# A selective-scan kernel: the readout moved to accumulating DMAs, VectorE's scan work cut into chunks of 512 columns

## The chip, the core and the metric

The kernel runs on one core of a Trainium2 chip, in one launch. Its engines are TensorE (PE; PEld is its weight load), VectorE (DVE), ScalarE (ACT), GpSimd (POOL) and SyncE (SP), each with an instruction stream of its own, held together by semaphores. The metric is the device time in microseconds (us).

## What is computed

One layer on `x` of shape (2, 128, 64, 256), all in float32. First a Mamba block on sequences of 128 time steps, with its result normalised and added to `x`; then a router and eight small experts, added again. The part that the change is about is the selective scan: 512 channels, 16 states each.

```python
def step(h, inps):
    dt_t, B_t, C_t, u_t = inps
    dA = jnp.exp(dt_t[..., None] * A)
    h = h * dA + dt_t[..., None] * B_t[:, None, :] * u_t[..., None]
    y = jnp.einsum('bds,bs->bd', h, C_t)
    return (h, y)
xs = (dt.transpose(1, 0, 2), Bm.transpose(1, 0, 2), Cm.transpose(1, 0, 2), u.transpose(1, 0, 2))
_, ys = lax.scan(step, h0, xs)
y = ys.transpose(1, 0, 2) + u * D_param
y = y * jax.nn.silu(z)
```

## The kernel before

The 64 columns `n` of `x` are worked on two at a time: 32 groups of 2 batches x 2 columns x 128 time steps = 512 positions (`G`). A group goes through four stages in four successive calls of `body(k, ...)`: `project` for group k+1, `scan` for group k, `mix` for group k-1, `experts` for group k-2. Each engine has its own `body`, in which the instructions of the four stages are interleaved by hand over 16 steps `s`, one for each state. So one step holds one state's scan beside pieces of the other stages.

For one state, a tile holds 128 channels on the partitions and four chunks of 512 positions (`DC` = 4, so 2048 columns). The scan of state `s` is:

- ACT, `decay` (L474): `da` = exp(dt x A), for the step after.
- PE, `broadcast_b` (L246) and `broadcast_c` (L254): a selection matmul spreads the row of B, or of C, over all 128 partitions into the PSUM banks `b_ps` and `c_ps`.
- DVE, `drive` (L712): `dbu_ps` = `dtu` x `b_ps`; then `step` (L722), the scan `h = h x da + dbu_ps` into `hbuf`. Each works on one half, that is two chunks or 1024 columns; a state has two halves.
- The readout `h x C`, added to `yacc`. For odd states DVE multiplies (`read_out`, L731); for even states ACT copies the row of C out of PSUM (`copy_c`, L565) and POOL multiplies (`gather`, L853). POOL adds the product to `yacc` for all states (`gather`, L861).

The buffers are handed on by counts: the scan of state s+2 may overwrite `hbuf[s % 2]` once the readout of state s is added (`y_added`). DVE's other work in these steps is `weigh` (L679, the experts' weighted sum), `convolve` (L697), `compensate` (L740), `discretise` (L768) and `low_rows` (L736). POOL's other work in a group is nine passes over a tile of 1024 columns (L873, L878, L882, L885, L891, L895) and three times `scale_and_bias` (L833 to L840). SP issues three transfers of 512 KB a group.

Of the kernel before, what the change touches and what calls it, by code (L numbers as in the profile page):

```python
# [20 lines left out]
F32 = mybir.dt.float32  # L21
# [11 lines left out]
G = TILES * T  # L33
# [18 lines left out]
def build(nc, x, w_in, w_out, w_x, w_dt, wr, w1, w2, wo, bo, vecs, rows, sel, ident, out):  # L52
    ctx = ExitStack()
    with ctx:
# [6 lines left out]
        def sem(name):  # L61
# [8 lines left out]
        c_s = sb("c_s", [P, G])  # L70
# [8 lines left out]
        a_neg = sb("a_neg", [P, DC, DS])  # L79
# [31 lines left out]
        b_ps = ps("b_ps", [P, G])  # L111
        c_ps = ps("c_ps", [P, G])
# [85 lines left out]
        def _(sp):  # L198
# [41 lines left out]
        def _(pe):  # L240
            def broadcast_b(k, par, s):
                if s == 0:
                    pe.wait_ge(rows_ready, k + 1)
                if not (first(k, 1) and s == 0):
                    pe.wait_ge(dbu_done, 2 * (DS * k + s))
                pe.matmul(b_ps[:, :], sel_r[:, s:s + 1].to_broadcast([P, P]), rows_r[par][:, :],  # L246
                          start=True, stop=True).then_inc(b_ready, 1)

            def broadcast_c(k, par, s):
                if s % 2 == 1:  # L250
                    pe.wait_ge(c_copied, DS // 2 * k + (s + 1) // 2)
                elif not (first(k, 1) and s == 0):
                    pe.wait_ge(hc_done, DS * k + s)
# [63 lines left out]
            def body(k, par, project=False, scan=False, mix=False, experts=False):  # L317
# [101 lines left out]
                for s in range(DS):  # L419
# [3 lines left out]
                    if scan:  # L423
                        broadcast_c(k, par, s)
# [553 lines left out]
```

## Time and profile before

| | us |
|---|---|
| median of 3 runs (5408.42 to 5411.77) | 5409.7 |
| the profiled execution | 5409.4 |
| its span in the trace | 5407.6 |

| engine | busy us | share of the span |
|---|---|---|
| DVE | 4976.4 | 92% |
| POOL | 4545.4 | 84% |
| PE | 4335.9 | 80% |
| ACT | 3672.7 | 68% |

The span is the part of an execution that the trace covers; 1.8 us lie outside it. Times that follow are from this one execution. "Busy" counts an engine as busy while an instruction of its own runs; waits for semaphores and DMA issues are not in it. "DVE 153.98" in a stretch of 160 us means 153.98 us of work in it.

### The profile page before, as it was taken

To read this page: it belongs to the slowest core of one execution; us is meant where nothing else is said; L and a number is where in the kernel's file an instruction comes from. 1 tells how busy PE (TensorE), PEld (TensorE's weight loads), DVE (VectorE), ACT (ScalarE), POOL (GpSimd) and SP (SyncE) were. 2 spreads that over 40 slices of the span, in tenths; PEclk is the share of its full clock that TensorE was granted. 3 is DMA by queue.
4 is the path that set the end of the run, shared out by engine and by line. 5 is a ranking of instruction groups with operands and counts; after the bars stand their busy time and mean duration, and the time that the engine had idled before them with its cause. 6 is when DMAs were issued, how large, how long until landed. Compare 5 with 4: busy or idle time off the path is not lost.

```text
span 5407.6 us, 52096 instructions
## 1 busy us (share of the span) xinstructions
PE 4335.9 (80%) x13696; PEld 2519.0 (47%) x13696; DVE 4976.4 (92%) x3754; ACT 3672.7 (68%) x6658; POOL 4545.4 (84%) x2232
## 2 busy tenths in 40 slices
PE   3358888888888788888888888788888888888789
PEld 1124444444444444544444444444444454445455
DVE  4999999999999999999999999999999999999961
ACT  4566766777666777676777676777676677676653
POOL 3888888988888998888998888898888998888960
PEclk6579999999999999999999999999999999999999
DMA  2000000000000000000000000000000000000000
GB/s 80 4 8 0 12 12 13 12 13 4 8 13 12 13 12 8 5 12 13 12 13 8 4 13 12 13 12 8 5 12 13 12 13 8 4 12 8 8 8 8
DMA packets 31160, 62.88 MB, mean 12 GB/s; under 512 B 5152, under 2 KB 5424, under 8 KB 30320
## 3 DMA queue, kind: packets, MB, share of 16 engines
q1 hardware_dynamic: 30832, 59.09, 3.3%
q8 instruction: 135, 2.21, 0.2%
q14 instruction: 193, 1.58, 0.1%
HBM read 42.31 MB, written 16.78 MB: 11 GB/s over the span
## 4 chain that ended last, share of the span: by engine, by line
POOL 24%; DVE 24%; issue 24%; PE 16%; ACT 11%; DVEq 1%; POOLq 0%; SPq 0%; ACTq 0%; DMA 0%
POOL yacc L861 12%; DVE hbuf L722 11%; POOL hbuf L853 10%; DVE dbu_ps L712 7%; PE f_ps L259 6%; DVE dtu L697 3%; ACT da L474 3%; PE r_ps L312 3%; PE r_ps L301 2%; PE f_ps L293 2%; ACT dtu L602 1%; DVE dtu L768 1%; PE b_ps L246 1%; ACT h L514 1%; ACT o_n L506 1%
## 5 line engine op out<-in xcount | busy, mean ns | idle before, releaser
L861 POOL TENSOR_TENSOR yacc<-yacc,hbuf 128x1024 f32<-128x1024 f32 x1024 | 2531.8, 2479 | 401.4 <-DVE hbuf L731 345.4
L722 DVE TENSOR_TENSOR_SCAN hbuf<-da,dbu_ps 128x1024 f32<-128x1024 f32 x1024 | 2338.0, 2283 | 59.4 <-ACT da L474 3.7
L474 ACT ACTIVATE da<-dt,a_neg 128x508 f32<-128x508 f32 x2048 | 1348.2, 710 | 16.3 <-issue 9.8
L853 POOL TENSOR_TENSOR hbuf<-hbuf,c_s 128x1024 f32<-128x1024 f32 x512 | 1211.5, 2366 | 149.5 <-ACT c_s L565 149.5
L712 DVE TENSOR_TENSOR dbu_ps<-dtu,b_ps 128x1024 f32<-128x1024 f32 x1024 | 1251.9, 1223 | 89.8 <-PE b_ps L246 69.0
L514 ACT ACTIVATE h<-f_ps,bn 128x512 f32<-128x512 f32 x1024 | 789.6, 771 | 722.4 <-PE f_ps L259 722.0
L293 PE MATMUL f_ps<-wo_s,h 128*128 128x256 f32 x4096 | 1057.6, 387 | 0.9 <-ACT h L514 0.9
L259 PE MATMUL f_ps<-h,w_s 128*128 128x512 f32 x2048 | 1038.6, 633 | 0.0
L259 PE MATMUL f_ps<-t_t,w_s 128*128 128x512 f32 x2048 | 955.7, 598 | 0.0
L293 PEld LDWEIGHTS f_ps<-wo_s,h 128*128 128x128 f32 x4096 | 752.7, 194 | 165.3 <-issue 71.8
L312 PE MATMUL r_ps<-x_t,w_in_s 128*128 128x512 f32 x1024 | 563.0, 677 | 188.6 <-DVE dtu L697 174.4
L731 DVE TENSOR_TENSOR hbuf<-hbuf,c_ps 128x1024 f32<-128x1024 f32 x512 | 621.9, 1215 | 45.2 <-PE c_ps L254 44.4
L254 PE MATMUL c_ps<-rows_r,sel_r 128*128 128x512 f32 x512 | 397.7, 777 | 244.1 <-DVE hbuf L731 244.1
L259 PEld LDWEIGHTS f_ps<-h,w_s 128*128 128x128 f32 x2048 | 406.5, 208 | 391.3 <-issue 378.4
L259 PEld LDWEIGHTS f_ps<-t_t,w_s 128*128 128x128 f32 x2048 | 388.7, 191 | 377.4 <-issue 365.5
L246 PE MATMUL b_ps<-rows_r,sel_r 128*128 128x512 f32 x512 | 283.8, 554 | 332.6 <-DVE dbu_ps L712 331.5
L679 DVE SCALAR_TENSOR_TENSOR t_acc<-f_ps,wgt,t_acc 128x512 f32<-128x512 f32 x512 | 373.2, 729 | 153.8 <-PE f_ps L294 153.8
L545 ACT ACTIVATE dtu<-r_ps,vec 128x512 f32<-128x512 f32 x128 | 88.0, 687 | 605.4 <-PE r_ps L312 605.4
L294 PE MATMUL f_ps<-bo_s,sel_r 128*128 128x256 f32 x1024 | 489.3, 478 | 0.0
L312 PEld LDWEIGHTS r_ps<-x_t,w_in_s 128*128 128x128 f32 x1024 | 199.2, 206 | 430.2 <-DVE dtu L697 223.0
L246 PEld LDWEIGHTS b_ps<-rows_r,sel_r 128*128 128x128 f32 x512 | 102.8, 201 | 540.5 <-DVE dbu_ps L712 512.1
L697 DVE SCALAR_TENSOR_TENSOR dtu<-r_ps,vec,dtu 128x508 f32<-128x508 f32 (+2 forms) x384 | 280.1, 729 | 28.7 <-ACT dtu L545 25.4
(90 smaller groups left out, 4275.6 us busy)
## 6 DMA issues: line engine op xcount, KB each, us to landing
x_in<-in_x SPq DMA_DIRECT2D x32, 512.0 KB, 3.4
t_acc<-in_x SPq DMA_DIRECT2D x32, 512.0 KB, 3.5
out_y<-t_acc SPq DMA_DIRECT2D x32, 512.0 KB, 2.7
w_s<-in_w SPq DMA_DIRECT2D x2, 2048.0 KB, 10.0
wo_s<-in_wo SPq DMA_DIRECT2D x1, 2048.0 KB, 16.6
w_in_s<-in_w_in SPq DMA_DIRECT2D x1, 1024.0 KB
w_out_s<-in_w_out SPq DMA_DIRECT2D x1, 512.0 KB
row<-in_rows SPq DMA_DIRECT2D x1, 260.0 KB
```

The source lines that it names most:

```text
L259: mm = pe.matmul(bank[:, :], w[:, e, c, half * P:(half + 1) * P], act[:, c, :], start=(c == 0), stop=(c == KC - 1))
L293: pe.matmul(out, h2[:, c, tile * P:(tile + 1) * P], wo_s[:, e, c, :], start=(c == 0), stop=False)
L294: mm = pe.matmul(out, sel_r[:, e:e + 1].to_broadcast([P, P]), bo_s[:, :], start=False, stop=True)
L312: mm = pe.matmul(bank, w_in_s[:, c, col:col + P], xt[:, c, :], start=(c == 0), stop=(c == KC - 1))
L474: ins = act.activation(by_time(da[s % 2][:, d, :], 1), by_time(dt[par][:, d, :], 1), ACT.Exp, scale=a_neg[:, d, s:s + 1])
L514: act.activation(h[:, half, :], bank(half)[:, :], ACT.Relu, scale=bn[:, layer, 0, e, half:half + 1], bias=bn[:, layer, 1, e, half:half + 1 ...
L697: dve.scalar_tensor_tensor(out=uv[:, :, back:T], in0=bank[:, :, 0:T - back], scalar=vec[:, col:col + 1], in1=uv[:, :, back:T], op0=ALU.mul ...
L712: dve.tensor_tensor(dbu_ps[:, :, :], dtu[par][:, part, :], spread(b_ps, part), ALU.mult).then_inc(dbu_done, 1)
L722: dve.tensor_tensor_scan(hf, df, dbu_ps[:, :, :].rearrange("p c t -> p (c t)"), 0.0, ALU.mult, ALU.add).then_inc(scan_done, 1)
L731: dve.tensor_tensor(hh, hh, spread(c_ps, two(half)), ALU.mult).then_inc(hc_done, 1)
L853: pool.tensor_tensor(h, h, c, ALU.mult).then_inc(hp_done, 1)
L861: pool.tensor_tensor(y, y, h, ALU.add).then_inc(y_added, 1)
```

## The change

C no longer goes through PE, ACT and `c_ps`: ACT copies the rows of B and C out of PSUM once a group (`bc_row`), SP stores the C rows to a scratch tensor in HBM (`c_hbm`), and for each state SP loads one row back, spread over 128 partitions, into one of two buffers `c_s`. POOL multiplies `h x C` for all states (`product`, 1024 columns) and DVE for none. The addition to `yacc` is done by a DMA that POOL issues and that accumulates into its destination (`add`). The bank that `c_ps` had becomes a second `b_ps`. DVE's drives and scans work on one chunk of 512 columns each: two drives, then their two scans. One tile, `a_neg`, is put into the place of its source.

```diff
-        c_s = sb("c_s", [P, G])
+        c_s = [sb(f"c_s{i}", [P, G]) for i in range(2)]
+        bc_row = sb("bc_row", [2 * DS, G])
+        c_hbm = nc.dram_tensor("c_hbm", (2, DS, G), F32, kind="Internal").ap()
...
-        b_ps = ps("b_ps", [P, G])
-        c_ps = ps("c_ps", [P, G])
+        b_ps = [ps(f"b_ps{i}", [P, G]) for i in range(2)]
...
+                def load_c(g, side, s):
+                    if not (first(g, 1) and s < 2):
+                        sp.wait_ge(hp_done, 2 * (DS * g + s - 1))
+                    sp.dma_start(c_s[s % 2][:, :], c_hbm[side, s:s + 1, :].to_broadcast([P, G])
+                                 ).then_inc(c_loaded[s % 2], 16)
+
+                for s in range(DS):
+                    if scan and s < DS - 1:
+                        load_c(k, par, s + 1)
...
+                    if project and s == 7:
+                        sp.wait_ge(c_row, p + 1)
+                        sp.dma_start(c_hbm[1 - par, :, :], bc_row[DS:2 * DS, :]).then_inc(c_stored, 16)
+                    if project and s == DS - 1:
+                        sp.wait_ge(c_stored, 16 * (p + 1))
+                        load_c(k + 1, 1 - par, 0)
...
-                if not (first(k, 1) and s == 0):
-                    pe.wait_ge(dbu_done, 2 * (DS * k + s))
-                pe.matmul(b_ps[:, :], sel_r[:, s:s + 1].to_broadcast([P, P]), rows_r[par][:, :],
+                if not (first(k, 1) and s < 2):
+                    pe.wait_ge(dbu_done, DC * (DS * k + s - 1))
+                pe.matmul(b_ps[s % 2][:, :], sel_r[:, s:s + 1].to_broadcast([P, P]), rows_r[par][:, :],
                           start=True, stop=True).then_inc(b_ready, 1)
-
-            def broadcast_c(k, par, s):
...
-                def copy_c(s):
...
                         act.copy(rows_r[1 - par][:, :], r_ps[:, :]).then_inc(hi_ready, 1)
+                        if not first(k, 0):
+                            act.wait_ge(c_stored, 16 * p)
+                        act.copy(bc_row[:, :], r_ps[0:2 * DS, :]).then_inc(c_row, 1)
...
-                def drive(s, half):
...
+                    if not (first(k, 1) and s == 0 and c < 2):
+                        dve.wait_ge(scan_done, DC * (DS * k + s) + c - 1)
+                    dve.tensor_tensor(dbu_ps[:, c % 2, :], dtu[par][:, c, :], b_ps[s % 2][:, :],
                                       ALU.mult).then_inc(dbu_done, 1)
 
-                def step(s, half):
+                def step(s, c):
                     i = DS * k + s
...
+                    if c % 2 == 0:
+                        if not (first(k, 1) and s < 2):
+                            dve.wait_ge(y_moved[c // 2], 16 * (i - 1))
+                        dve.wait_ge(exp_done, 2 * i + 1 + c // 2)
+                    dve.wait_ge(dbu_done, DC * i + c + 1)
+                    dve.tensor_tensor_scan(hbuf[s % 2][:, c, :], da[s % 2][:, c, :], dbu_ps[:, c % 2, :], 0.0,
                                            ALU.mult, ALU.add).then_inc(scan_done, 1)
 
-                def read_out(g, s, half):
...
+                def advance(s, half):
+                    for c in (2 * half, 2 * half + 1):
+                        drive(s, c)
+                    for c in (2 * half, 2 * half + 1):
+                        step(s, c)
 
                 def low_rows():
                     lo = rows_r[1 - par][HALF:P, :]
+                    dve.wait_ge(c_row, p + 1)
                     dve.wait_ge(hi_ready, p + 1)
...
-                def gather(g, into, s, half):
...
+                def product(g, s, half):
+                    i, h = DS * g + s, hbuf[s % 2][:, two(half), :]
+                    if half == 0:
+                        pool.wait_ge(c_loaded[s % 2], 8 * DS * g + 16 * (s // 2 + 1))
+                    pool.wait_ge(scan_done, DC * i + 2 * half + 2)
+                    c = c_s[s % 2][:, :].unsqueeze(1).to_broadcast([P, 2, G])
+                    pool.tensor_tensor(h, h, c, ALU.mult).then_inc(hp_done, 1)
+
+                def may_add(g, s, half):
+                    i = DS * g + s
+                    pool.wait_ge(hp_done, 2 * i + 1 + half)
                     if s == 0 and half == 0:
                         pool.wait_ge(skip_ready, g + 1)
                     if s > 0:
+                        pool.wait_ge(y_moved[half], 16 * i)
+
+                def add(into, s, half):
+                    y, h = into[:, two(half), :], hbuf[s % 2][:, two(half), :]
+                    pool.dma_start(y, h, accum_op=ALU.add).then_inc(y_moved[half], 16)
 
                 for s in range(DS):
                     half = s % 2
...
+                    if scan and s > 0:
+                        may_add(k, s - 1, 0)
+                        product(k, s - 1, 1)
+                        add(yacc[par], s - 1, 0)
...
-                    if scan:
-                        gather(k, yacc[par], s, 0)
+                    if scan and s > 0:
+                        may_add(k, s - 1, 1)
+                        product(k, s, 0)
+                        add(yacc[par], s - 1, 1)
+                    elif scan and not mix:
+                        product(k, 0, 0)
```

At the turn of a group (step 0 of `mix`) POOL does the same for the last state of the group before, with a tiny addition into `half_bn` between its two adds, and `gated` waits for the adds to land.

How the instructions stand shows at three places. The first is VectorE in step 5, behind the last `convolve`, before:

```order
L697 SCALAR_TENSOR_TENSOR dtu<-r_ps,vec,dtu 128x4x125
L712 TENSOR_TENSOR dbu_ps<-dtu,b_ps 128x1024
L722 SCALAR_TENSOR_TENSOR hbuf<-da,dbu_ps 128x1024
L712 TENSOR_TENSOR dbu_ps<-dtu,b_ps 128x1024
L731 TENSOR_TENSOR hbuf<-hbuf,c_ps 128x1024
L722 SCALAR_TENSOR_TENSOR hbuf<-da,dbu_ps 128x1024
```

and now (L713 is the drive, L723 the scan, "x2" two in a row):

```order
L699 SCALAR_TENSOR_TENSOR dtu<-r_ps,vec,dtu 128x4x125
L713 TENSOR_TENSOR dbu_ps<-dtu,b_ps 128x512 x2
L723 SCALAR_TENSOR_TENSOR hbuf<-da,dbu_ps 128x512 x2
L713 TENSOR_TENSOR dbu_ps<-dtu,b_ps 128x512 x2
L723 SCALAR_TENSOR_TENSOR hbuf<-da,dbu_ps 128x512 x2
```

A drive and its scan no longer stand next to each other, and the readout's product is gone from this engine.

The second is POOL around step 4 of `mix` (L878, then L881: the residual plus beta), before:

```order
L853 TENSOR_TENSOR hbuf<-hbuf,c_s 128x1024
L861 TENSOR_TENSOR yacc<-yacc,hbuf 128x1024
L853 TENSOR_TENSOR hbuf<-hbuf,c_s 128x1024
L861 TENSOR_TENSOR yacc<-yacc,hbuf 128x1024 x3
L878 TENSOR_TENSOR t_acc<-t_acc,row 128x1024
```

and now:

```order
L843 TENSOR_TENSOR hbuf<-hbuf,c_s 128x1024
L855 DMA yacc<-hbuf 128x1024
L843 TENSOR_TENSOR hbuf<-hbuf,c_s 128x1024
L855 DMA yacc<-hbuf 128x1024
L881 TENSOR_TENSOR t_acc<-t_acc,row 128x1024
L843 TENSOR_TENSOR hbuf<-hbuf,c_s 128x1024
L855 DMA yacc<-hbuf 128x1024
```

Products and issues now alternate, and an issue stands behind the product of the other half.

The third is SP's queue from the load of `x_in` to the store of the C rows; before, only `x_in`, `t_acc` and `out_y` stood in it (here with buffer numbers):

```order
L241 DMA x_in<-in_x 128x2x512
L227 DMA c_s0<-c_hbm 128x512
L227 DMA c_s1<-c_hbm 128x512
L227 DMA c_s0<-c_hbm 128x512
L227 DMA c_s1<-c_hbm 128x512
L227 DMA c_s0<-c_hbm 128x512
L244 DMA c_hbm<-bc_row 16x512
L227 DMA c_s1<-c_hbm 128x512
```

Each row of C is a transfer of its own, 16 in a group, in one queue with the three of 512 KB.

## Rows read from the trace of the kernel before

**Rows 1.** The page of the profile: the span, and part 1.

```profile
span 5407.6 us, 52096 instructions
...
PE 4335.9 (80%) x13696; PEld 2519.0 (47%) x13696; DVE 4976.4 (92%) x3754; ACT 3672.7 (68%) x6658; POOL 4545.4 (84%) x2232
```

**Rows 2.** Busy time of one stretch: length, then PE, PEld, DVE, ACT, POOL (instructions).

```profile
2680.00:2840.00 160.00, 131.88 (x430) 77.42 (x429) 153.98 (x117) 114.30 (x208) 140.91 (x69) 0.96 0.03 11
```

**Rows 3.** Groups by line: operation, count | busy us, mean ns | idle before, releaser.

```profile
L861 POOL TENSOR_TENSOR yacc<-yacc,hbuf 128x1024 f32<-128x1024 f32 x1024 | 2531.8, 2479 | 401.4 <-DVE hbuf L731 345.4
L722 DVE TENSOR_TENSOR_SCAN hbuf<-da,dbu_ps 128x1024 f32<-128x1024 f32 x1024 | 2338.0, 2283 | 59.4 <-ACT da L474 3.7
...
L853 POOL TENSOR_TENSOR hbuf<-hbuf,c_s 128x1024 f32<-128x1024 f32 x512 | 1211.5, 2366 | 149.5 <-ACT c_s L565 149.5
L712 DVE TENSOR_TENSOR dbu_ps<-dtu,b_ps 128x1024 f32<-128x1024 f32 x1024 | 1251.9, 1223 | 89.8 <-PE b_ps L246 69.0
...
L731 DVE TENSOR_TENSOR hbuf<-hbuf,c_ps 128x1024 f32<-128x1024 f32 x512 | 621.9, 1215 | 45.2 <-PE c_ps L254 44.4
```

**Rows 4.** Timeline of VectorE in steps 2 to 5 of one group: start us, length us.

```profile
2681.60 0.75 DVE L697 SCALAR_TENSOR_TENSOR dtu<-r_ps,vec,dtu 128x508 f32<-128x508 f32 x1
...
2683.57 1.22 DVE L712 TENSOR_TENSOR dbu_ps<-dtu,b_ps 128x1024 f32<-128x1024 f32 x1
2684.89 2.29 DVE L722 TENSOR_TENSOR_SCAN hbuf<-da,dbu_ps 128x1024 f32<-128x1024 f32 x1
2687.10 0.71 DVE L697 SCALAR_TENSOR_TENSOR dtu<-r_ps,vec,dtu 128x500 f32<-128x500 f32 x1
...
2692.67 1.22 DVE L712 TENSOR_TENSOR dbu_ps<-dtu,b_ps 128x1024 f32<-128x1024 f32 x1
2693.80 1.22 DVE L731 TENSOR_TENSOR hbuf<-hbuf,c_ps 128x1024 f32<-128x1024 f32 x1
2694.93 2.28 DVE L722 TENSOR_TENSOR_SCAN hbuf<-da,dbu_ps 128x1024 f32<-128x1024 f32 x1
2697.12 0.72 DVE L679 SCALAR_TENSOR_TENSOR t_acc<-f_ps,wgt,t_acc 128x512 f32<-128x512 f32 x1
2697.77 0.73 DVE L697 SCALAR_TENSOR_TENSOR dtu<-r_ps,vec,dtu 128x500 f32<-128x500 f32 x1
...
2710.29 2.29 DVE L722 TENSOR_TENSOR_SCAN hbuf<-da,dbu_ps 128x1024 f32<-128x1024 f32 x1
2712.62 1.23 DVE L712 TENSOR_TENSOR dbu_ps<-dtu,b_ps 128x1024 f32<-128x1024 f32 x1
...
2842.84 0.72 DVE L697 SCALAR_TENSOR_TENSOR dtu<-r_ps,vec,dtu 128x508 f32<-128x508 f32 x1
```

**Rows 5.** The same table by form: the long VectorE operations and those of 512 columns.

```profile
L740 DVE SCALAR_TENSOR_TENSOR yacc<-zs,yacc 128x2048 f32<-128x2048 f32 x32 | 122.4, 3825 | 11.7 <-ACT zs L631 11.7
...
L768 DVE TENSOR_TENSOR dtu<-dtu,dt 128x2048 f32<-128x2048 f32 x32 | 92.4, 2889 | 11.3 <-POOL dt L895 11.3
...
L736 DVE TENSOR_TENSOR rows_r<-r_ps,rows_r 64x512 fp32r<-64x512 f32 x32 | 22.2, 695 | 10.8 <-ACT rows_r L612 9.8
```

**Rows 6.** Timeline of POOL in the same group.

```profile
2686.62 2.35 POOL L861 TENSOR_TENSOR yacc<-yacc,hbuf 128x1024 f32<-128x1024 f32 x1 [0.16 <-POOL hbuf L853]
2688.93 2.35 POOL L853 TENSOR_TENSOR hbuf<-hbuf,c_s 128x1024 f32<-128x1024 f32 x1
...
2761.09 0.20 POOL L833 TENSOR_TENSOR ln_tmp<-ln_var,consts 128x4 f32<-128x4 f32 x1
...
2762.76 2.35 POOL L861 TENSOR_TENSOR yacc<-yacc,hbuf 128x1024 f32<-128x1024 f32 x1
```

**Rows 7.** The queue (packets, MB, share of 16 engines); issues, KB, us to landing.

```profile
q1 hardware_dynamic: 30832, 59.09, 3.3%
...
t_acc<-in_x SPq DMA_DIRECT2D x32, 512.0 KB, 3.5
out_y<-t_acc SPq DMA_DIRECT2D x32, 512.0 KB, 2.7
```

More of the change, by code:

```diff
@@ L559, in gate_z @@
                     act.activation(zs[:, d, :], r_ps[:, :], ACT.Silu).then_inc(zs_ready, 1)
-                def copy_c(s):
-                    act.wait_ge(c_ready, DS * k + s + 1)
-                    if not (first(k, 1) and s == 0):
-                        act.wait_ge(hp_done, DS * k + s)
-                    act.copy(c_s[:, :], c_ps[:, :]).then_inc(c_copied, 1)
                 def copy_xt(c):
@@ L586, in body @@
                     expert_part(s, 0)
-                    if scan and s % 2 == 0:
-                        copy_c(s)
                     if mix and s == 5:
@@ L703, in body, with drive @@
                 u, tmp, log = dtu[1 - par], yacc[1 - par], zs
-                def drive(s, half):
-                    part = two(half)
-                    if half == 0:
+                def drive(s, c):
+                    if c == 0:
                         if s == 0:
@@ L709, in drive @@
                         dve.wait_ge(b_ready, DS * k + s + 1)
-                    if not (first(k, 1) and s == 0 and half == 0):
-                        dve.wait_ge(scan_done, 2 * (DS * k + s) + half)
-                    dve.tensor_tensor(dbu_ps[:, :, :], dtu[par][:, part, :], spread(b_ps, part),
+                    if not (first(k, 1) and s == 0 and c < 2):
+                        dve.wait_ge(scan_done, DC * (DS * k + s) + c - 1)
+                    dve.tensor_tensor(dbu_ps[:, c % 2, :], dtu[par][:, c, :], b_ps[s % 2][:, :],
@@ L773, in body @@
                     if scan:
-                        drive(s, 0)
-                    if s > 0 and s % 2 == 0 and scan:
-                        read_out(k, s - 1, 1)
-                    elif s == 0 and mix:
-                        read_out(f, DS - 1, 1)
-                    if scan:
-                        step(s, 0)
+                        advance(s, 0)
                     if due:
@@ L789, in body @@
                     if scan:
[L790 to L793 removed]
+                        advance(s, 1)
                     if experts and s % 2 == 1 and s < DS - 1:
```

91 lines of the change are left out of this document (30 added, 61 removed).

## The prediction

> **What bounds the kernel now.** I read the page's busy shares first: VectorE works 92% of the span, POOL 84%, PE 80%, ACT 68% [rows 1]. An average hides the ends, so next a stretch from the middle: in 160 us VectorE works 153.98, POOL 140.91, PE 131.88 [rows 2]. VectorE is nearly full there, POOL not far behind. Then the timeline gives the period: the first tap of step 2 starts at 2681.60 and again at 2842.84 [rows 4], so a group takes 161.2 us and a step 10.08. The 32 groups make 5160 of the span's 5407.6 us; the rest is start and end, which the change hardly touches. So I work out the new period of one group and multiply the difference by 32. The profiled execution (5407.6 in the span, 1.8 outside it) lies 0.3 us under the median.
>
> **VectorE's part.** Starts show what an instruction costs its engine. A drive followed by its own scan: 2683.57 to 2684.89, 1.32 us. A drive followed by a readout product, and that by a scan: 1.13 each. A scan followed by something independent: 2.20; one followed directly by the next drive: 2710.29 to 2712.62, 2.33 [rows 4]. So a dependence on the instruction in front costs 0.12 to 0.19 us more. By the program a group has 16 drives of the first kind, 16 of the second, 16 products, 22 scans of the third kind and 10 of the fourth: 21.1 + 18.1 + 18.1 + 48.4 + 23.3 = 129.0 us.
>
> After it there are 64 drives and 64 scans of 512 columns and no products. An operation of 512 columns takes 0.695 us where 1024 take 1.22 [rows 3, 5], so half the columns save 0.53, and a drive costs 1.13 - 0.53 = 0.60. No row shows a scan of 512. It costs at least half of 2.20, 1.10, and at most 2.20 - 0.53 = 1.67; since the time for its columns should halve and only a fixed part like the drive's 0.07 (1.13 less 2 x 0.53) should stay, I take (2.20 - 0.07) / 2 + 0.07 = 1.135, next to the low end. Now 64 x 0.60 + 64 x 1.135 = 111.0, **18.0 less**. The dependence costs vanish because another instruction stands between drive and scan. The waits for `c_ps` (44.4) and for `b_ps` (69.0) [rows 3] go too, 113 us or 3.5 a group, since `b_ps` has two banks. VectorE alone would then allow 161.2 - 21.5 = 139.7 us a group.
>
> Here the Trainium skill speaks against smaller instructions: "VectorE: DVE Perf Modes", section The DRAIN you can't avoid, says that the next operation cannot issue until the pipe of the one before is empty. By that each costs its whole duration, 64 x (0.695 + 1.22) = 122.6 instead of 111.0. The trace disagrees for independent neighbours: the weigh at 2697.12 lasts 0.72 and the next starts 0.65 later [rows 4].
>
> **POOL's part.** It loses 1024 adds and gains 512 products, so per group it has 32 products, and the nine other passes and three `scale_and_bias` stay. A pass costs 2.31 us (2686.62 to 2688.93), a `scale_and_bias` 1.67 (2761.09 to 2762.76) [rows 6]: 41 x 2.31 + 3 x 1.67 = 99.7 us. To this come 32 DMA issues of I each. No row shows POOL issuing a DMA. It costs something, at least as much as POOL's smallest instruction, 0.20 [rows 6], and I bound it above by a whole pass, 2.31. I have nothing nearer and take the middle, I = 1.3. POOL's work is then 99.7 + 41.6 = 141.3 us a group.
>
> **The accumulating DMA.** This is new as a wait. Before an add of a half, POOL waits until the add of the same half one step earlier has landed, and between the two issues stands a product: the chain add, landing, product, issue has to fit in a step. Behind POOL in that wait stand the other half's product, and through `y_moved` VectorE's scan two states on; with two `hbuf` that one has a step of slack. With L from issue to landing, the chain takes L + 2.31 + I + 0.16 (what a semaphore's answer costs POOL, [rows 6]).
>
> L has no row. A plain transfer of 512 KB lands in 2.7 to 3.5 us; the queue moved 59.09 MB in 3.3% of 16 engines' span, so 512 KB need 3.3% x 5407.6 x 0.524 / 59.09 = 1.58 us of all 16 [rows 7], and 1.1 to 1.9 is fixed, 1.5 in the middle. Below, L = 2.7, an add as cheap as a store. Above, L = 7.0, two transfers one after the other. An add reads two operands and writes one, so I take the movement twice, 3.16, the fixed part once, and behind it the row of C that each step now loads (256 KB, 0.79): L = 1.5 + 3.16 + 0.79 = 5.45. The chain is then 9.22 us.
>
> The Trainium skill bears on this: "Collectives: The Full Stack", section The bandwidth ceiling, has an add in the DMA at half a copy's rate because it needs two source reads; "DMA: Bandwidth & Descriptors", section Anatomy of one DMA, gives 2.0 us fixed and 436 GB/s for a transfer issued by POOL. Together they would make L an estimated 2.0 + 2.4 = 4.4, plus 0.6 for the C row, 5.0, and the chain 8.8. No run here shows either yet.
>
> **The sum.** I go through the 16 steps and take what ends last in each. POOL's own work is 2 x (2.31 + 1.3) = 7.22 in a light step, 8.89 with a `scale_and_bias`, 9.53 with one more pass, 11.84 with two. So eight steps (2, 3, 5, 6, 9, 10, 14, 15) are set by the chain, 8 x 9.22 = 73.8; seven (0, 1, 4, 7, 8, 12, 13) by a pass, 66.7; step 11 by two, 11.8: **152.3 us**. VectorE needs 4 x 0.60 + 4 x 1.135 + 0.65 = 7.59 in a light step, 9.54 with three taps (3 x 0.65), 11.4 with `compensate`, 10.5 with `discretise` [rows 4, 5]; where it overtops the others (2, 3, 9, 15) it adds 0.6 + 2.2 + 1.3 = 4.1 if nothing runs ahead, none if the step of slack takes it all. Middle: 154.4. That is 6.8 less than 161.2, times 32: 218 us. 5407.6 - 218 + 1.8 = **5191, I say 5190**.
>
> At no cost I take: PE loses 512 broadcasts of C and had 28 us of 160 free [rows 2], and a B row may now come a state early; ACT loses 256 copies and gains 32. The second copy of the rows delays `low_rows` by one copy of 512 columns on ACT, 32 times; `low_rows` waits 10.8 us in all today [rows 5], so ACT is ahead; if not, at the 0.695 that 512 columns take VectorE it costs 22 us. The C row's load is issued when the product of two states earlier is done, and needed two products and three issues later, 2 x 2.31 + 3 x 1.3 = 8.5 us; a 512 KB load lands in 3.5 [rows 7]. Without that cover POOL waits for it and with it the chain.
>
> **The rivals.** *A landing is too slow (slower).* Place: POOL's wait before each add. The chain passes today's step when L + I > 10.08 - 2.47 = 7.61; the forecast has 6.75, so 0.9 us decide. At L = 7.0 the chain is 10.77, 16 steps 172.3 (step 11's 11.8 adds 1.1): 12.2 more than today, and 5407.6 + 32 x 12.2 + 1.8 = **5800**. For it: 1 MB to add in each step, twice read, where the queue has been nearly idle, and C rows in between. Against: the fixed part of today's transfers is small. *Issues eat POOL (slower).* At I = 2.31 POOL's work is 99.7 + 73.9 = 173.6: 12.4 more, also about 5805; it decides above I = 1.92. *VectorE sets the pace.* If L + I is about 5, POOL and chain stay under 8 us and the group falls to 139.7: 5407.6 - 32 x 21.5 + 1.8 = **4721**. If each small instruction cost its whole duration, 11.6 a group come back, about 5093. *Nothing moves:* chain and POOL land within 0.3 us of 161.2 a group, an accident.
>
> **How the numbers follow.** 0.2% is 11 us, about what a measurement of this kernel can tell from no change. The forecast, a group of 148 to 159 us (4990 to 5340), gets 0.42; VectorE's pace or near it (under 4990) 0.16; nothing 0.06; a slow landing 0.25; dear issues 0.11. So faster 0.58, same 0.06, slower 0.36. The range leaves out the lowest tenth, where VectorE alone sets the pace without loss, and the highest, L + I well above 9: 4840 to 5720.
>
> **What would show it.** Right: L near 5.5, POOL's waits before the adds on the landing of `yacc`, VectorE's scans at 1.2 us each and its readout row gone, VectorE busy under 90% in the middle, a group near 154. Wrong: L + I above 7.6; products waiting for `c_s`; a scan of 512 columns well over 1.22 us; VectorE still full with a shorter group, which would mean that the adds are hidden.

## The result, and the profile after

The changed kernel takes **5286.95 us** (median of 4 runs, 5276.08 to 5293.98) against 5410.74 for the kernel before: a ratio of 0.9767, 95% interval 0.9747 to 0.9787, 124 us less. Forecast were 5190 us and 218 less, in a band of 4990 to 5340. The profiled execution took 5276.08 us. From its page (span, busy time, queues, the chain that ended last by engine, and of each kind of transfer the KB and the median us to landing):

```profile
span 5274.2 us, 54554 instructions
...
PE 4201.9 (80%) x13184; PEld 2440.0 (46%) x13184; DVE 4395.6 (83%) x5290; ACT 3565.5 (68%) x6434; POOL 4127.3 (78%) x2776
...
q0 software_dynamic: 147456, 536.94, 51.8%
q1 hardware_dynamic: 105584, 194.39, 13.2%
...
DMA 36%; issue 20%; POOL 17%; PE 12%; ACT 9%; DVE 6%; POOLq 1%; SPq 0%; DVEq 0%; ACTq 0%
...
yacc<-hbuf POOLq DMA_DIRECT2D x1024, 512.0 KB, 6.1
c_s<-c_hbm SPq DMA_DIRECT2D x512, 256.0 KB, 3.6
```

Beside [rows 1]: VectorE is no longer full (83% after 92%), POOL has become freer too (78% after 84%), and no engine reaches 84%. The chain that ended last runs over landings for 36% of the span. The queue of adds (q0) was not there before; q1 carries 194 MB instead of the 59 of [rows 7]. The groups of the same page (count | busy us, mean ns | idle before, and what ended most of it):

```profile
L843 POOL TENSOR_TENSOR hbuf<-hbuf,c_s 128x1024 f32<-128x1024 f32 x1024 | 2546.1, 2486 | 598.8 <-DMA yacc<-hbuf 419.9
L723 DVE TENSOR_TENSOR_SCAN hbuf<-da,dbu_ps 128x512 f32<-128x512 f32 x2048 | 2382.1, 1204 | 430.0 <-DMA yacc<-hbuf 417.3
L713 DVE TENSOR_TENSOR dbu_ps<-dtu,b_ps 128x512 f32<-128x512 f32 x2048 | 1309.9, 684 | 88.9 <-PE b_ps L263 60.2
...
L855 POOL DMA_DIRECT2D yacc<-hbuf x1024 | 1027.8, 1005 | 4.3 <-issue 3.5
...
L681 DVE SCALAR_TENSOR_TENSOR t_acc<-f_ps,wgt,t_acc 128x512 f32<-128x512 f32 x512 | 374.8, 732 | 239.6 <-PE f_ps L303 238.8
...
L824 POOL TENSOR_TENSOR ln_tmp<-ln_var,consts 128x4 f32<-128x4 f32 x96 | 46.1, 480 | 271.3 <-ACT t_t L492 271.2
```

Against [rows 3]: the products of VectorE and the adds of POOL are gone. New are 417.3 us in which VectorE's scans wait for a landing, and 419.9 in which POOL's products do. The wait for `b_ps` stays (69.0 before, 60.2 now), and `weigh` waits 238.8 us for PE's `f_ps`, where it waited 153.8 before.

VectorE's queue accounts for the result: it works 4976.4 - 4395.6 = 580.8 us less, 18.15 a group; what it waits for landings takes back 417.3, for `f_ps` 85.0, and `b_ps` and `c_ps` together give 53.2 (8.8 + 44.4): 580.8 - 417.3 - 85.0 + 53.2 = 131.7 of the 133.4 us by which the span is shorter. The small operations of VectorE, by form, answer to [rows 5]:

```profile
L740 DVE SCALAR_TENSOR_TENSOR yacc<-zs,yacc 128x2048 f32<-128x2048 f32 x32 | 73.1, 2283 | 11.7 <-ACT zs L633 11.7
L768 DVE TENSOR_TENSOR dtu<-dtu,dt 128x2048 f32<-128x2048 f32 x32 | 73.0, 2281 | 11.3 <-POOL dt L898 11.3
...
L752 DVE TENSOR_TENSOR lg<-lg,sm 128x16 f32<-128x16 f32 x32 | 37.9, 1184 | 1.1
L736 DVE TENSOR_TENSOR rows_r<-r_ps,rows_r 64x512 fp32r<-64x512 f32 x32 | 22.2, 695 | 27.6 <-ACT bc_row L614 27.5
```

The first two, `compensate` and `discretise`, took 3825 and 2889 ns before. And L752, with 16 columns, takes 1.18 us, as long as a scan of 512; it did before too (1.16). The experiments come back to this. `low_rows` (L736) waits 27.6 us for the second copy of the rows, where it waited 10.8 [rows 5]; of the 22 us that the prediction named as the worse case it pays 17. VectorE's timeline in steps 10 and 11 of one group (start us, length us):

```profile
2701.33 1.28 DVE L713 TENSOR_TENSOR dbu_ps<-dtu,b_ps 128x512 f32<-128x512 f32 x2
2702.52 2.32 DVE L723 TENSOR_TENSOR_SCAN hbuf<-da,dbu_ps 128x512 f32<-128x512 f32 x2
2705.77 1.29 DVE L713 TENSOR_TENSOR dbu_ps<-dtu,b_ps 128x512 f32<-128x512 f32 x2 [0.92 <-PE b_ps L263]
2707.68 2.33 DVE L723 TENSOR_TENSOR_SCAN hbuf<-da,dbu_ps 128x512 f32<-128x512 f32 x2 [0.61 <-DMA yacc<-hbuf]
...
2711.10 2.32 DVE L723 TENSOR_TENSOR_SCAN hbuf<-da,dbu_ps 128x512 f32<-128x512 f32 x2
2713.34 0.72 DVE L681 SCALAR_TENSOR_TENSOR t_acc<-f_ps,wgt,t_acc 128x512 f32<-128x512 f32 x1
```

Two drives cost 2702.52 - 2701.33 = 1.19 us, two scans 2713.34 - 2711.10 = 2.24. POOL's timeline beside it:

```profile
2698.99 2.35 POOL L843 TENSOR_TENSOR hbuf<-hbuf,c_s 128x1024 f32<-128x1024 f32 x1
2701.28 0.92 POOL L855 DMA_DIRECT2D yacc<-hbuf  x1
2701.94 2.67 POOL L843 TENSOR_TENSOR hbuf<-hbuf,c_s 128x1024 f32<-128x1024 f32 x1
2704.24 1.20 POOL L855 DMA_DIRECT2D yacc<-hbuf  x1
2707.63 2.37 POOL L843 TENSOR_TENSOR hbuf<-hbuf,c_s 128x1024 f32<-128x1024 f32 x1 [2.19 <-DMA yacc<-hbuf]
2709.94 0.86 POOL L855 DMA_DIRECT2D yacc<-hbuf  x1
```

Behind an issue the next instruction starts after 0.66 us, but its record is then 0.3 longer (2.67 instead of 2.35), and so is the issue behind it (1.20): the lateness is carried until POOL next stands idle. An issue costs 0.9 us: 0.61 to 0.66 at the next start and 0.3 of lateness. From the issue at 2701.28 to the next one of the same half at 2709.94, with landing and product between them, are 8.66 us.

### The profile page after: what moved, and what is told of

Its sections match the earlier page's. It is cut to its first block, busy times and chain, and to the rows that moved or that the text cites. A ratio compares the mean times of both kernels' runs of the same rounds, so it can differ in the third digit from the quotient of the medians.

```text
span 5274.2 us, 54554 instructions
## 1 busy us (share of the span) xinstructions
PE 4201.9 (80%) x13184; PEld 2440.0 (46%) x13184; DVE 4395.6 (83%) x5290; ACT 3565.5 (68%) x6434; POOL 4127.3 (78%) x2776
## 3 DMA queue, kind: packets, MB, share of 16 engines
q0 software_dynamic: 147456, 536.94, 51.8%
## 4 chain that ended last, share of the span: by engine, by line
DMA 36%; issue 20%; POOL 17%; PE 12%; ACT 9%; DVE 6%; POOLq 1%; SPq 0%; DVEq 0%; ACTq 0%
DMA yacc<-hbuf 36%; POOL hbuf L843 10%; PE f_ps L268 4%; DVE hbuf L723 3%; POOL yacc L855 2%; ACT da L481 2%; PE r_ps L310 2%; PE f_ps L302 2%; DVE dtu L699 2%; PE r_ps L321 1%; ACT h L521 1%; POOL ln_scale L828 1%; POOL zs L894 1%; DVE dbu_ps L713 1%; PE r_ps L386 1%
## 5 line engine op out<-in xcount | busy, mean ns | idle before, releaser
L843 POOL TENSOR_TENSOR hbuf<-hbuf,c_s 128x1024 f32<-128x1024 f32 x1024 | 2546.1, 2486 | 598.8 <-DMA yacc<-hbuf 419.9
L723 DVE TENSOR_TENSOR_SCAN hbuf<-da,dbu_ps 128x512 f32<-128x512 f32 x2048 | 2382.1, 1204 | 430.0 <-DMA yacc<-hbuf 417.3
L713 DVE TENSOR_TENSOR dbu_ps<-dtu,b_ps 128x512 f32<-128x512 f32 x2048 | 1309.9, 684 | 88.9 <-PE b_ps L263 60.2
L481 ACT ACTIVATE da<-dt,vec 128x508 f32<-128x508 f32 x2048 | 1343.4, 707 | 44.7 <-DVE hbuf L723 37.5
L268 PE MATMUL f_ps<-t_t,w_s 128*128 128x512 f32 x2048 | 995.2, 618 | 90.1 <-DVE t_acc L681 89.1
L855 POOL DMA_DIRECT2D yacc<-hbuf x1024 | 1027.8, 1005 | 4.3 <-issue 3.5
L681 DVE SCALAR_TENSOR_TENSOR t_acc<-f_ps,wgt,t_acc 128x512 f32<-128x512 f32 x512 | 374.8, 732 | 239.6 <-PE f_ps L303 238.8
L263 PE MATMUL b_ps<-rows_r,sel_r 128*128 128x512 f32 x512 | 327.9, 640 | 52.7 <-DVE dbu_ps L713 52.7
L310 PE MATMUL r_ps<-w_out_s,yacc 128*128 128x256 f32 x1024 | 258.3, 410 | 67.4 <-DVE dtu L699 66.7
L310 PEld LDWEIGHTS r_ps<-w_out_s,yacc 128*128 128x128 f32 x1024 | 208.2, 206 | 125.5 <-DVE dtu L699 75.5
L824 POOL TENSOR_TENSOR ln_tmp<-ln_var,consts 128x4 f32<-128x4 f32 x96 | 46.1, 480 | 271.3 <-ACT t_t L492 271.2
```

What stands on the lines that cost most here:

```text
L268: mm = pe.matmul(bank[:, :], w[:, e, c, half * P:(half + 1) * P], act[:, c, :], start=(c == 0), stop=(c == KC - 1))
L310: mm = pe.matmul(r_ps[:, j * DM:(j + 1) * DM], yacc_f[:, c, tile * P:(tile + 1) * P], w_out_s[:, c, :], start=(c == 0), stop=(c == DC - 1))
L481: ins = act.activation(by_time(da[s % 2][:, d, :], 1), by_time(dt[par][:, d, :], 1), ACT.Exp, scale=a_neg[:, d, s:s + 1])
L713: dve.tensor_tensor(dbu_ps[:, c % 2, :], dtu[par][:, c, :], b_ps[s % 2][:, :], ALU.mult).then_inc(dbu_done, 1)
L723: dve.tensor_tensor_scan(hbuf[s % 2][:, c, :], da[s % 2][:, c, :], dbu_ps[:, c % 2, :], 0.0, ALU.mult, ALU.add).then_inc(scan_done, 1)
L843: pool.tensor_tensor(h, h, c, ALU.mult).then_inc(hp_done, 1)
```

## The experiments

All are edits of the changed kernel. First two tables that the readings below use. The length of each step, from its first drive to the next step's first drive, is a mean over groups 3 to 28 of the trace, in us ("at once", "mixed" and "light" are runs that follow):

```
step     before  after  at once  mixed  light
0          8.79   8.60     7.53   8.80   8.03
1         10.79  10.27     9.82  10.29  10.28
2         10.57  12.45     9.52  10.15   9.45
3         10.69   9.85     9.66   9.89   9.72
4         10.58   9.44     9.44   9.44   9.44
5         10.06   9.09     9.15   8.64   9.35
6          8.74   9.08     9.08   9.08   9.08
7          9.85  11.16     9.06   9.08  10.37
8          8.74   8.70     7.51   7.51   7.90
9         12.71  11.24    12.88  14.37  11.59
10        10.87   8.79    13.31   8.60   9.70
11         8.76   7.87     7.50   8.07   7.50
12        10.16  12.85     8.33  12.94  13.17
13         9.61   8.84     9.89   8.76   8.76
14         8.74   7.55     8.45   7.56   7.51
15        11.94  11.78    17.59  11.86  11.74
group    161.61 157.56   158.73 155.03 153.59
```

The second is VectorE's account of each profiled execution in us: the span, its work, what of it lies in four operations that read SBUF alone (L740, L752, L768 and the weights' product L761), and its waits for landings, for `f_ps` and for `b_ps`:

```
run                     span   busy  four ops  landing   f_ps   b_ps
before                5407.6 4976.4     268.6      0.0  153.8   69.0
after                 5274.2 4395.6     197.8    417.3  238.8   60.2
e1_half_wide          5282.1 4386.4     203.0    370.9  224.6   52.0
e2_wait_after_product 5475.6 4646.5     461.7    383.6  256.6   33.4
e3_add_at_once        5286.3 4404.7     216.3    211.1  335.6  167.4
e4_two_c_rows         5239.3 4384.3     199.2    355.6  249.4   59.6
e6_split_subtract     5277.7 4467.8     270.3    335.0  245.7   58.9
e9_adds_on_pool       6039.9 4975.5     784.1    662.0  202.4   48.4
e10_mixed_order       5189.2 4439.4     246.3    269.8  251.8   64.0
e11_mixed_split_b     5203.1 4501.4     312.1    227.0  272.7    7.8
e12_light_transfers   5137.6 4433.3     257.4    197.7  279.4   75.9
```

(In e9 "landing" is the wait for POOL's own add.)

**Undo the chunks: drives and scans of 1024 columns again (e1).** The counts of the semaphores follow.

```diff
-                    for c in (2 * half, 2 * half + 1):
-                        drive(s, c)
-                    for c in (2 * half, 2 * half + 1):
-                        step(s, c)
+                    drive(s, half)
+                    step(s, half)
```

> The changed kernel with VectorE's drives and scans back at 1024 columns (one drive, its scan), all else as changed. If the adds' chain (add, landing, product, issue) sets the step, VectorE has about 13% of its time free and takes the 5.8 us a group that the dependent pairs cost (32 x 1.32 + 32 x 2.33 = 116.8 against 111.0) out of that: 5290 to 5340 us. If VectorE's own work sets it, 32 x 5.8 = 186 us more: about 5470.

Measured: 5283.59 us, 0.977 (0.9753 to 0.9786), the same as with chunks. This half of the change is worth nothing here. VectorE's own work alone does not set the pace: with the change it works 137.0 of the 157.6 us of a group (groups 3 to 28).

**Product first, then the wait for the landing (e2).** A tiny POOL instruction behind the product carries the wait.

```diff
-                        may_add(k, s - 1, 0)
                         product(k, s - 1, 1)
+                        may_add(k, s - 1, 0)
+                        pool.tensor_tensor(half_bn[:, (s + 7) % DS:(s + 7) % DS + 1], consts[:, 0, 0:1], consts[:, 0, 0:1], ALU.add)
                         add(yacc[par], s - 1, 0)
```

> POOL multiplies first and waits for the landing of the add before only then (a tiny POOL instruction carries the wait), so the product leaves the chain from one add to the next: landing 6.1 + issue 0.9 + about 0.4 = 7.4 us instead of 9.5 a step. Chain theory: POOL and VectorE set the step next, about 145 us a group against 157: 4900 us. Release theory (VectorE's scan waits for the landing of the add two states before, and that add is issued too late): the adds are issued no earlier, 5230 to 5350. Work theory (POOL's own work): the tiny instructions cost 32 x 0.3 us a group, 5590.

Measured: 5493.08 us, 1.0158 (1.0141 to 1.0175), 206 us slower than the change and in none of the three ranges. All of POOL's waits for landings, those of the tiny instructions included, fall from 489.8 to 83.9 us (those of its products from 419.9 to 1.4), and yet the time rises: this wait of POOL's by itself does not set it. The edit costs POOL work too (4336.8 us busy instead of 4127.3). Where the 201 us of the span lie shows in the account: VectorE works 251 us more, 264 of it in the four operations. By form:

```profile
L752 DVE TENSOR_TENSOR lg<-lg,sm 128x16 f32<-128x16 f32 x32 | 244.6, 7643 | 1.1
```

A subtraction of 16 columns takes 7.6 us, at step 12, which grows from 12.85 to 19.72, as much as the whole group (157.6 to 164.4).

**Each add right behind its own product (e3).**

```diff
-                        may_add(k, s - 1, 0)
                         product(k, s - 1, 1)
-                        add(yacc[par], s - 1, 0)
+                        may_add(k, s - 1, 1)
+                        pool.tensor_tensor(half_bn[:, s:s + 1], consts[:, 0, 0:1], consts[:, 0, 0:1], ALU.add)
+                        add(yacc[par], s - 1, 1)
...
-                        may_add(k, s - 1, 1)
                         product(k, s, 0)
-                        add(yacc[par], s - 1, 1)
+                        may_add(k, s, 0)
+                        pool.tensor_tensor(half_bn[:, s:s + 1], consts[:, 0, 0:1], consts[:, 0, 0:1], ALU.add)
+                        add(yacc[par], s, 0)
```

> Each add is issued right behind its own product (behind a tiny POOL instruction that carries the waits), not behind the product of the other half: landings come one product and one issue, about 3.2 us, sooner after the scan, and the product is out of the chain. Chain theory: as in the run with the wait behind the product, about 4900. Release theory: VectorE's 417 us of waits for landings go, 4870 to 4950, clearly below that run. Work theory: POOL waits for its own product before each issue, 32 x 0.5 us a group, 5500 or more.

Measured: 5287.78 us, 0.9776 (0.976 to 0.9792): no change, and none of the three ranges. But inside it much moved. VectorE's wait for landings halves (417.3 to 211.1), steps 0 to 8 shrink from 88.6 to 80.8 us, and steps 9 to 15 grow from 68.9 to 78.0. There POOL reaches `scale_and_bias` of LN_T and LN_C later, ACT waits for it with its normalising (3.9 and 4.9 us a group), PE stands 8.6 us at its transposes (6.0 with the change), and VectorE waits for `b_ps` 5.7 us at step 11 and for `f_ps` 2.9 at step 15.

**Two rows of C a group instead of 16 (e4).**

```diff
-                    if scan and s < DS - 1:
+                    if scan and s < 1:
                         load_c(k, par, s + 1)
```

> Only the first two of a group's 16 rows of C are loaded; the later states are multiplied by those (a part of the readout is replaced). If the C rows' transfers lengthen the adds' landing (6.1 us; I had put 0.79 of it down to them), the landing falls to about 5.3 and the chain theory gives 15 x 0.8 x 32 = 380 us less: 4900. If the landing is the add's own, nothing moves: 5270 to 5290.

Measured: 5248.01 us, 0.9703 (0.9686 to 0.9719). The landing falls from 6.1 to 4.7 us by the median, so the C rows cost it 1.4 (by the mean from 5.9 to 5.1, 0.8), and the wait of POOL's products for it falls from 419.9 to 81.2 us. The time falls by only 39, a tenth of what the chain theory gave: POOL then waits for VectorE's scans (66.0 before the edit, 239.7 with it).

**Three moves in POOL's order (e5 to e7).** e5: `scale_and_bias` of LN_O, for which POOL waits 6.3 us a group for ACT at step 6, behind that step's second add. e6: the second subtraction of step 11 behind that step's second add. e7: both.

```diff
-                    if mix and s == 6:
-                        scale_and_bias(LN_O, f)
...
+                    if mix and s == 6:
+                        scale_and_bias(LN_O, f)
                     if mix and s == 9:
                         scale_and_bias(LN_T, f)
```

> One POOL instruction group moves: scale_and_bias of the block's norm at step 6 stands behind that step's second product and add, not ahead of them. In the changed kernel POOL waits there 6.3 us a group for ACT (trace: its first instruction waits for t_t), and the product and add behind it wait with it; VectorE then waits 2.1 us at step 7 and 1.0 at step 8 for a landing. Theory of the held queue: these 3.1 us go, up to 32 x 3.1 = 100 us: 5190 to 5250. Landing theory (the transfer's 6.1 us set those waits): no change, 5270 to 5300. Rival: ACT and PE get the norm later and pass the wait on, 5290 to 5400.

> At step 11 POOL runs two passes of softplus's subtraction in a row ahead of a product and an add; here the second stands behind that add. VectorE waits 3.6 us a group for a landing at step 12 of the changed kernel. Held queue: about 2.3 us a group come back, 32 x 2.3 = 74 us, 5200 to 5240. Landing theory: no change. Rival: the passes of steps 12 and 13 are just later by as much and VectorE waits at 13 instead: 5270 to 5300.

> Both moves at once. Held queue: the sum of the two, 5100 to 5180. Landing theory: 5270 to 5300. If each only hands the wait on, the sum is under half of the single gains.

Measured: 5271.48 (0.9746, 0.973 to 0.9763), 5270.54 (0.974, 0.9723 to 0.9756) and 5271.06 us (0.9738, 0.9722 to 0.9754). Each is some 16 us under the change, inside the landing theory's range; the intervals overlap with the change's 0.9747 to 0.9787, so a gain is not shown, and both moves together give no more than one. In e5 step 7 falls from 11.16 to 9.06 and step 8 rises from 8.70 to 10.13. In e6 the landing wait of step 12 falls from 3.64 to 1.1 us a group, and the four operations, L752 among them, rise by 72.5 us: step 12 stays at 12.76.

**The adds as POOL instructions, the rest as changed (e9).**

```diff
-                    pool.dma_start(y, h, accum_op=ALU.add).then_inc(y_moved[half], 16)
+                    pool.tensor_tensor(y, y, h, ALU.add).then_inc(y_moved[half], 1)
```

> The adds are POOL instructions again, for all states, all else as changed (C rows by transfer, all products on POOL, 512 columns on VectorE, two banks for B). POOL then has 73 passes and three scale_and_bias a group, 73 x 2.31 + 5.0 = 173.6 us, and is full: 5410 + 32 x 12.0 = about 5790, if the accumulating transfer's worth is the POOL time that it saves. If its issues and landings eat most of that, 5300 to 5500.

Measured: 6038.21 us, 1.1161 (1.1143 to 1.118), above both ranges. The DMA is worth 751 us to this kernel. POOL is full: in groups 3 to 28 it works 178.1 of the 181.5 us of a group (173.6 had been expected), so its own work sets this time. VectorE waits for it in two ways: 662.0 us for the adds, and 586 us more than with the change inside its four operations (784.1 against 197.8). These are hardly a cost on top of POOL's work, for POOL in turn waits only 2.6 us a group for VectorE. VectorE's timeline in step 12 of one group:

```profile
390.98 0.17 DVE L750 TENSOR_REDUCE sm<-lg 128x2 f32<-128x16 f32 x1
391.19 15.73 DVE L752 TENSOR_TENSOR lg<-lg,sm 128x16 f32<-128x16 f32 x1
406.84 1.28 DVE L713 TENSOR_TENSOR dbu_ps<-dtu,b_ps 128x512 f32<-128x512 f32 x2
```

and POOL's:

```profile
390.76 2.35 POOL L855 TENSOR_TENSOR yacc<-yacc,hbuf 128x1024 f32<-128x1024 f32 x1
393.05 2.35 POOL L898 TENSOR_TENSOR dt<-dt,zs 128x1024 f32<-128x1024 f32 x1
...
404.53 2.36 POOL L898 TENSOR_TENSOR dt<-dt,zs 128x1024 f32<-128x1024 f32 x1
```

L752 starts while POOL works and ends at 406.92; POOL's seventh pass in a row ends at 406.89, and nothing of POOL stands ready behind it. The reduction of the same 16 columns just ahead took 0.17 us. So an operation with both inputs in SBUF can wait through a whole row of POOL's passes, and all of VectorE's queue waits behind it. It does not always. In 20 of the 32 groups L752 takes 15.6 to 15.8 us, but in ten 1.8, the rest of the pass that runs, though the next pass follows at once:

```profile
2209.40 2.35 POOL L855 TENSOR_TENSOR yacc<-yacc,hbuf 128x1024 f32<-128x1024 f32 x1
...
2209.97 1.82 DVE L752 TENSOR_TENSOR lg<-lg,sm 128x16 f32<-128x16 f32 x1
...
2211.71 2.35 POOL L898 TENSOR_TENSOR dt<-dt,zs 128x1024 f32<-128x1024 f32 x1
```

L768 gets its turn between two passes in 27 groups, and the pass beside it then takes 4.4 us instead of 2.35. What decides between the two is open. The operations that read one input from PSUM do not wait for POOL: `weigh` never takes more than 0.75 us, a scan of 512 columns never more than 1.22, with the change or in e9. The Trainium skill states the mechanism ("SBUF — State Buffer", section SBUF: two separate sides): VectorE and GpSimd share one pair of SBUF ports under an exclusive lock, which an operation of VectorE with two SBUF inputs, or one in a two-port mode, also wants, and the loser blocks altogether while the winner's instruction runs. The trace agrees that either engine waits for the other; the wait is for one instruction in L752's ten groups and for seven in the twenty.

**At once for states 0 to 7, the change's order from 8 on (e10).** Steps 0 to 8 of e3 joined to steps 9 to 15 of the change:

```diff
-                    if scan and s > 0:
+                    if scan and 0 < s < 9:
+                        product(k, s - 1, 1)
+                        may_add(k, s - 1, 1)
+                        pool.tensor_tensor(half_bn[:, s:s + 1], consts[:, 0, 0:1], consts[:, 0, 0:1], ALU.add)
+                        add(yacc[par], s - 1, 1)
+                    elif scan and s >= 9:
                         may_add(k, s - 1, 0)
                         product(k, s - 1, 1)
                         add(yacc[par], s - 1, 0)
```

and likewise at the second place. 

> Edit: the adds of states 0 to 7 stand right behind their own products (as in the run with every add at once), those of states 8 to 15 where the change has them. Theory A, independent steps: each stretch of the group keeps the length it had in the kernel it comes from, steps 0 to 8 take 79.9 us (88.6 with the change) and steps 9 to 15 68.9, a group 148.8 instead of 157.6, so about 5005 us, ratio 0.925. Theory B, lateness handed on: what steps 0 to 8 gain turns into waits in steps 9 to 15 (PE's b_ps at step 11, PE's f_ps at step 15, landings at 12), steps 9 to 15 grow from 68.9 to 76 or more, a group 155 to 158, 5220 to 5290 us, ratio 0.965 to 0.978.

Measured: **5193.84 us**, 0.9596 (0.958 to 0.9612), 93 us under the change and faster than both kernels. The expectation had summed e3's steps 0 to 8 to 79.9; by the table they are 80.8, so theory A's group is 149.7, not 148.8. Measured are 155.0. Of the 7.9 us that the first stretch could gain it keeps 5.8 (88.6 to 82.9), and the second gives 3.2 back (68.9 to 72.2), nearly all in step 9 (11.24 to 14.37). The group is the lower end of theory B's, the time 26 us below its range. Part of the loss is again L740, at step 9:

```profile
L740 DVE SCALAR_TENSOR_TENSOR yacc<-zs,yacc 128x2048 f32<-128x2048 f32 x32 | 122.2, 3819 | 11.4 <-ACT zs L633 11.4
```

49 us more than with the change, as POOL's product now runs beside it.

**Light transfers (e12).**

```diff
-                    y, h = into[:, two(half), :], hbuf[s % 2][:, two(half), :]
+                    y, h = into[:, 2 * half, :], hbuf[s % 2][:, 2 * half, :]
```

and the edit of e4. 

> Each accumulating transfer carries one chunk instead of two (256 KB, so the readout of chunks 1 and 3 is left out), and only 2 of the 16 rows of C are loaded in a group, so the readout uses rows of C that are not its own. Both theories expect a landing of 4.0 us or less (6.1 with the change, 4.7 with two rows of C) and hardly a wait of VectorE or POOL for it. Theory A, the landing sets the pace: the 12.5 us of a group in which VectorE waits for landings fall away, a group near 145, about 4890 us, ratio 0.90. Theory B, lateness handed on: the waits go over to PE's banks and to POOL's for ACT and VectorE, a group 153 to 156, 5140 to 5240 us, ratio 0.95 to 0.97.

Measured: 5142.57 us, 0.95 (0.9484 to 0.9516).

```profile
yacc<-hbuf POOLq DMA_DIRECT2D x1024, 256.0 KB, 3.7
```

The landing is 3.7 us, and VectorE's wait for it falls by 220 us. The time falls by 144, a group from 157.6 to 153.6: theory B's number. The rest came back as `f_ps` (41 us), the four operations (60) and `b_ps` (16).

**What is left in step 12 (e11, e13).** e11 is e10 with the move of e6, and with PE's `broadcast_b` of the next state moved to the head of its step:

```diff
                     expert_part(s, 0)
+                    if scan and s < DS - 1:
+                        broadcast_b(k, par, s + 1)
...
                     expert_part(s, 1)
-                    if scan and s < DS - 1:
-                        broadcast_b(k, par, s + 1)
```

> Edit: the mixed order of adds (states 0 to 7 at once), the second subtraction of step 11 moved behind that step's second add, and PE's broadcast of the next row of B moved ahead of the other matmuls of its step. Mixed order alone: a group of 155.0, 5194 us, VectorE's waits 3.7 at step 12 for landings and 2.2 at steps 1 and 11 for b_ps. Theory A (the waits left are each the price of one fixed slot): the two moves take 2.5 at step 12 and 2.2 off, a group near 150.5, 5045 us, ratio 0.933. Theory B (a VectorE operation with both inputs in SBUF lasts until POOL's running instruction ends, so the subtraction of the largest logit at step 12 takes over the wait): step 12 stays near 12.8, and only the b_ps part comes off, a group of 153 to 155, 5120 to 5190 us, ratio 0.947 to 0.96.

e13 adds to it, in `logits` (L752):

```diff
-                    dve.tensor_tensor(lg[:, :, :], lg[:, :, :], sm[:, 0, :].unsqueeze(2).to_broadcast([P, GN, NE]),
-                                      ALU.subtract).then_inc(lg_step, 1)
+                    dve.tensor_scalar(lg[:, :, :], lg[:, :, :], 0.0, None, ALU.add).then_inc(lg_step, 1)
```

> As the run before it, and the subtraction of the largest logit (128x16, both inputs in SBUF) is replaced by an addition of zero to the same 128x16 elements (one input in SBUF); the largest logit is then not taken off ahead of the exponential, which cancels in the softmax. Theory A (the operation is slow because POOL's work beside it slows every VectorE operation of SBUF): it keeps 1 us or more, and step 12 its length. Theory B (only an operation with two inputs in SBUF waits for POOL's running instruction): it takes 0.2 us instead of 1.2 to 4, step 12 falls from about 12.8 to 9.5 to 10.5, a group by 2 to 3 us, 65 to 105 us less than the run before it, if nothing else is late behind it.

Measured: 5199.28 us (0.9603, 0.9587 to 0.9619) and 5191.99 us (0.9595, 0.9579 to 0.9611), both as e10. In e11 the wait for `b_ps` all but goes (64.0 to 7.8 us) and that for landings falls by 43; the four operations (66 more) and `f_ps` (21 more) take it back. Theory B named the place, and even its gain on `b_ps` did not reach the time (9 us above its range). VectorE in e11, step 12:

```profile
2523.26 0.17 DVE L750 TENSOR_REDUCE sm<-lg 128x2 f32<-128x16 f32 x1
2523.46 3.89 DVE L752 TENSOR_TENSOR lg<-lg,sm 128x16 f32<-128x16 f32 x1
2527.27 1.28 DVE L713 TENSOR_TENSOR dbu_ps<-dtu,b_ps 128x512 f32<-128x512 f32 x2
```

and POOL:

```profile
2522.05 2.95 POOL L902 TENSOR_TENSOR dt<-dt,zs 128x1024 f32<-128x1024 f32 x1
2524.36 2.94 POOL L843 TENSOR_TENSOR hbuf<-hbuf,c_s 128x1024 f32<-128x1024 f32 x1
2526.66 1.48 POOL L855 DMA_DIRECT2D yacc<-hbuf  x1
```

POOL's product ends at 2527.30, L752 at 2527.35. In e13 theory B fell: with one SBUF input the operation still takes 3.54 us on average.

```profile
L752 DVE TENSOR_SCALAR lg<-lg 128x16 f32<-128x16 f32 x32 | 113.3, 3542 | 1.1
```

Theory A's reason does not hold either, since the reduction beside it keeps its 0.17. Which operations wait is thus more than "two inputs in SBUF". The Trainium skill's rule, cited with e9, has the two-port modes as a second class; whether this addition ran in one, no run shows. A form of L752 that reads PSUM was not tried.

## Why the prediction was right in sign and too large in size

- **VectorE's part.** Forecast 18.0 us of work less a group, measured 18.15. The prices held: 32 x (1.19 + 2.24) = 109.8 for drives and scans, forecast 111.0. Independent operations of 512 columns still start 0.60 apart where one lasts 0.684. The prediction saw the Trainium skill against this, but took half of what it says: "VectorE: DVE Perf Modes", The DRAIN you can't avoid, adds that a next operation which is not held starts earlier. The trace agrees. But 2.1 us of the 18.15 come from L740 and L768, (122.4 - 73.1 + 92.4 - 73.0) / 32, which stood in the prediction at their length before [rows 5], as if that were their own; about 16 are left of the 18.0. And the wait for `b_ps` did not go: the second bank does not help where PE itself comes late. e1 shows that of what the chunks save nothing reaches the end.
- **POOL's part.** I was taken in the middle of its bounds, 1.3; it is 0.9. POOL's work is 4127.3 / 32 = 129.0 us a group, not 141.3.
- **The landing.** L was 5.45 and is 6.1. The movement is 51.8% x 5274.2 / 1024 = 2.67 us of all 16 engines (forecast 3.16), 1.7 times a plain transfer's 1.58; the "twice" of "Collectives: The Full Stack", The bandwidth ceiling, is near. The C row costs 1.4 by the medians and 0.8 by the means (e4), forecast 0.79.
- **The chain has a term too many.** "L + 2.31 + I + 0.16" counts the issue twice: L already runs from the issue to the landing. Measured it is 6.1 + 0.16 + 2.31 = 8.57, and the rows above have 8.66 from issue to issue. The forecast 9.22 was thus too long although its L was too short.
- **The sum is the step that failed.** "I go through the 16 steps and take what ends last in each" gives with the measured terms, the issue counted once, 8 x 8.57 + 7 x (2 x (2.31 + 0.9) + 2.31) + (2 x (2.31 + 0.9) + 2 x 2.31) = 140.7, and at most some 6 more where VectorE's own work is longer (9.4 in a step with three taps, 9.8 with `compensate` or `discretise`); a group takes 157.6. That the forecast group, 154.4, came within 3.2 us is luck: the issue that was counted twice and the larger I hid most of the miss. Step by step the sum is wrong both ways: steps 11 and 14 are shorter than the chain (7.9, 7.6), about VectorE's own work of 2 x 1.19 + 2 x 2.24 + 0.65 = 7.5, and steps 2, 7, 12 and 15 are longer than all that was priced in them. What it left out are waits that are not in the chain: POOL for ACT at step 6 (6.3 us a group), VectorE for `f_ps` (3.1 in groups 3 to 28), and VectorE's operations on SBUF for POOL (1.3 in L752 and L761). In queues with a fixed order these hand lateness on. e3 takes 206 us off VectorE's landing wait and gains none of it; e12 takes 220 off and gains 144.
- **The rivals.** The landing was not too slow: L + I is 7.0, of which only L, 6.1, is in the chain, and 7.61 would have decided. Issues did not eat POOL, and VectorE does not set the pace (e1). Of what the prediction named as signs, POOL's waits on the landing, scans of 1.2 us and VectorE under 90% came; L near 5.5 (6.1) and a group near 154 (157.6) did not.

Shown by edits: that chunks give nothing, that the DMA gives 751 us against adds on POOL, that lighter transfers give 144, that another order of the adds gives 93. The 586 us of e9 and the 264 of e2 in four operations are read from the traces; no run took the wait for POOL away. Neither the move of VectorE's products to POOL nor the second bank was undone alone. Which wait closes the ring in e10, at 155 us a group with VectorE at 86% and POOL at 82%, stays open.

## What to carry to other kernels

When the bound moves off one engine, the new period isn't the largest price in each step. Count a cost in a chain once: a landing that is timed from its issue holds the issue. List who waits for whom in each queue's order, since a wait removed at one slot turns up at the next. Make VectorE's account (busy, and its idle time by releaser) for each version; it says in one line where a gain went. Read it beside the work of the engine that VectorE waits for: in e9 the 586 us are POOL's work seen from VectorE. And it may pay to keep small VectorE operations on SBUF alone out of stretches in which POOL works without a gap; no run here shows the gain.

## What the runs showed of the hardware that was not expected

- A VectorE operation of 16 columns on SBUF lasted 15.6 to 15.8 us behind seven POOL passes in 20 groups of e9, 1.8 behind one in ten, and 0.17 where POOL was idle.
- A DMA issue delays POOL's next start by 0.61 to 0.66 us and its later work by 0.9.
- An accumulating transfer of 512 KB lands in 6.1 us beside C rows and in 4.7 nearly without them; 256 KB in 3.7. The Trainium skill's 2.0 us and 436 GB/s ("DMA: Bandwidth & Descriptors", Anatomy of one DMA), with the bytes counted twice as in the prediction, give an estimated 4.4 and 3.2.
